# Graph attention with two residual norms: head 0's probabilities transposed in blocks by VectorE, the skip's bias added by GpSimd, output statistics one turn later

## The diff under test

In the turns 1 to 14 head 0's tiles go the way of those of heads 1 and 2: VectorE transposes their blocks, into the memory of `probT[3]`, which is free until slot 18, and 16 further DMAs per turn put them into `probT[0]`. ScalarE now copies both halves of the support's product out of PSUM (128x512 where it was 128x256), and the bias of the skip half is added once per graph by GpSimd, in SBUF, after its split of head 3. ScalarE empties x1T, q and k one slot earlier in its own order. The statistics of the output's norm are taken in slot 4 of the next turn, from y kept in two buffers, and the output is written at the end of that turn. `scrap` and the separate `head_scale` fall away to make room.

```diff
-MOVED = (1, 2)
+MOVED = (0, 1, 2)
+LATE_STATS2 = 4
+LATE_OUT, END_LATE_OUT = 19, 9
+AHEAD_JOBS = ("x1t", "q", "k")
...
+        self.emptied_at = {s - (name in AHEAD_JOBS and self.heads): name for s, name in self.job.items()}
...
-        scrap = sb("scrap", [P, N], BF16)
+        turned_0 = probT[H - 1][:].rearrange("p c (j x) -> p c j x", j=NB)
...
-        y2 = sb("y2", [P, NB, P])
+        y2 = [sb(f"y2_{i}", [P, NB, P]) for i in range(2)]
...
+            def move_head_0(t):
+                sp.wait_ge(s_blocks, t.block_no(FIRST_MOVED + NB))
+                sp.wait_ge(s_value, t.g)
+                sp.nop(nofuse=True)
+                for k, a in itertools.product(range(QS), range(QS)):
+                    c = (a + k) % QS
+                    sp.dma_start(probT[0][c * Q:(c + 1) * Q, a, :].rearrange("r (j x) -> r j x", j=NB),
+                                 turned_0[a * Q:(a + 1) * Q, c, :, :]).then_inc(s_moved_0, 16)
...
+                if t.moved:
+                    move_head_0(t)
                 if t.next:
                     load_f2(t, 3)
                 if t.moved:
                     move_pair(t)
...
                 if t.before.moved:
+                    pe.wait_ge(s_moved_0, moves(t.moved_turns))
                     pe.wait_ge(s_moved_pair, moves(t.moved_turns))
...
+                        elif h in t.before.moved:
+                            probs = probT[h][:, :, b * P:(b + 1) * P].rearrange("p a (i q) -> p i a q", i=NB)
...
-                    nc.scalar.copy(to[:, at:at + 2, :], into[:].rearrange("p (b n) -> p b n", b=2)[:, :, 0:P])\
-                        .then_inc(s_support, 1)
-                    return
+                    if t.prev:
+                        act.wait_ge(s_pre, t.g)
+                    op = nc.scalar.copy(to[:, at:at + 2, :], into[:].rearrange("p (b n) -> p b n", b=2))
...
-                    if s in t.job and t.job[s] in SCALAR_JOBS:
-                        side_out(t, t.job[s])
+                    if t.emptied_at.get(s) in SCALAR_JOBS:
+                        side_out(t, t.emptied_at[s])
...
-                            nc.scalar.activation(scrap[:], adj_sb[q][:, b, :], ACT.Identity,
+                            nc.scalar.activation(adj_sb[q][:, b, :], adj_sb[q][:, b, :], ACT.Identity,
...
-                into = turned[:, :, :, h - PAIR[0], :]
+                if h == 0 and i == 0:
+                    dve.wait_ge(s_value, t.g)
+                into = turned_0 if h == 0 else turned[:, :, :, h - PAIR[0], :]
...
-                    if t.job.get(s, "")[-3:-1] == "sp":
-                        bias_skip(t, t.job[s])
...
+                    if s == LATE_STATS2 and t.late_out:
+                        dve.wait_ge(*read(t.before, "o3"))
+                        if due(g - 3):
+                            dve.wait_ge(s_out, g - 3)
+                        row_stats(y2[1 - t.p], stats2, mean_var2, s_stats2, g - 2, range(NB))
...
+            def bias_skip(t, graph, names):
+                for name in names:
+                    pool.wait_ge(*read(t, name))
+                pool.wait_ge(s_bias, 1)
+                nc.gpsimd.tensor_tensor(skip[graph % 2], skip[graph % 2], bias_row[:].rearrange("p (o n) -> p o n", o=1)
+                                        .broadcast_to([P, NB, P]), ALU.add).then_inc(s_skip, 1)
...
                 if t.heads:
                     split(t, 3)
+                if t.next and t.heads:
+                    bias_skip(t, g + 1, ("sp0", "sp1"))
```

More of the change, by code:

```diff
@@ L108, in __init__ @@
         self.dense = 2 <= g <= GRAPHS + 1
+        self.late_out = 3 <= g <= GRAPHS
+        self.own_out = g >= GRAPHS
         self.later = SECOND_LATER if g == SECOND else LAST_LATER if g == GRAPHS else 0
@@ L127, in __init__ @@
             self.read_end[place] += 1
[L128 to L131, removed]
         self.base = before.base + NB * before.dense + H * NB * before.heads if before else 0
@@ L249, in build @@
         pairT = sb("pairT", [P, QS, NB, len(PAIR), P])
-        scrap = sb("scrap", [P, N], BF16)
+        turned_0 = probT[H - 1][:].rearrange("p c (j x) -> p c j x", j=NB)
         headsT_sb = sb("headsT_sb", [P, N])
         recip = sb("recip", [P, NB, H])
-        head_scale = sb("head_scale", [P, NB, H])
+        head_scale = recip
         stats = sb("stats", [P, NB, 6])
@@ L294, in build @@
         s_f2_all = [sem(f"f2_all_loaded{h}") for h in range(H)]
+        s_moved_0 = sem("head0_blocks_moved")
         s_moved_pair = sem("heads_1_and_2_blocks_moved")
@@ L322, in build @@
         s_lo = sem("w_lo_ready")
-        s_support = sem("support_copied")
+        s_skip = sem("skip_biased")
         s_bias = sem("bias_row_ready")
@@ L448, in _ @@
                     move_pair(t)
-                if t.dense:
-                    sp.wait_ge(s_out, g - 1)
+                for graph in [g - 3] * t.late_out + [g - 2] * t.own_out:
+                    sp.wait_ge(s_out, graph + 1)
                     sp.nop(nofuse=True)
-                    sp.dma_start(rows(out, g - 2), out_sb[:]).then_inc(s_stored, 16)
+                    sp.dma_start(rows(out, graph), out_sb[:]).then_inc(s_stored, 16)
             sp.wait_ge(s_stored, 16 * GRAPHS)
@@ L541, in side_job @@
                 elif place[:4] == "flip":
-                    pe.wait_ge(s_probT, t.flip_no(DENSE + NB - 1) + 1 if not t.heads else t.flip_no(FIRST_MOVED - (2 if place == "flip0" else 1)) + 1)
+                    pe.wait_ge(s_probT, t.flip_base + NB * t.dense - (1 if place == "flip0" and t.heads else 0))
                 if name == "f2":
@@ L614, in side_out @@
                     at = 2 * int(name[-1])
-                    to = support[t.p] if name[:5] == "first" else support[1 - t.p]
-                    nc.scalar.copy(to[:, at:at + 2, :], into[:].rearrange("p (b n) -> p b n", b=2)[:, :, 0:P])\
-                        .then_inc(s_support, 1)
-                    return
+                    to = xw[t.p] if name[:5] == "first" else xw[1 - t.p]
+                    if t.prev:
+                        act.wait_ge(s_pre, t.g)
+                    op = nc.scalar.copy(to[:, at:at + 2, :], into[:].rearrange("p (b n) -> p b n", b=2))
                 op.then_inc(s_read[t.place[name]], 1)
@@ L631, in write_out @@
                 for b in range(NB):
-                    op = nc.scalar.activation(out_sb[:, b, :], y2[:, b, :], ACT.Identity, scale=rstd2[:, b:b + 1],
+                    op = nc.scalar.activation(out_sb[:, b, :], y2[graph % 2][:, b, :], ACT.Identity, scale=rstd2[:, b:b + 1],
                                               bias=centre2[:, b:b + 1])
@@ L660, in copy_flipped @@
                         act.wait_ge(s_value, t.g)
+                    if t.group(s) == H - 1 and t.moved:
+                        act.wait_ge(s_moved_0, moves(t.moved_turns + 1))
                 h, i = t.group(s), s % NB
@@ L707, in _ @@
                         relu_v(t)
-                    if s == WRITE_OUT and t.dense:
+                    if s == (END_LATE_OUT if t.own_out else LATE_OUT) and t.late_out:
+                        write_out(g - 3)
+                    if s == WRITE_OUT and t.own_out:
                         write_out(g - 2)
@@ L831, in add_skip @@
                 dve.wait_ge(s_att, t.g)
-                for name in ("first_sp0", "first_sp1") if t.g == 1 else ("sp0", "sp1"):
-                    dve.wait_ge(*read(t.before if t.g == 1 else t.before.before, name))
+                dve.wait_ge(s_skip, t.g)
                 nc.vector.tensor_tensor(chain, chain, skip[1 - t.p], ALU.add).then_inc(s_pre, 1)
@@ L855, in scale_heads @@
                                         .broadcast_to([P, NB, H, D]), ALU.mult).then_inc(s_att, 1)
[L857 to L868, removed]
             def bias_v(t):
@@ L880, in dense_out @@
                 dve.wait_ge(s_side, t.side[name] + 1)
-                if i == 0 and due(t.g - 2):
-                    dve.wait_ge(s_out, t.g - 2)
+                if i == 0 and due(t.g - 3):
+                    dve.wait_ge(s_out, t.g - 3)
                 nc.vector.reciprocal(d_recip[:, i:i + 1], d_sums[:, i:i + 1]).then_inc(s_dinv, 1)
                 dve.wait_ge(s_dinv, NB * (t.g - 2) + i + 1)
-                nc.vector.scalar_tensor_tensor(out=y2[:, i, :], in0=bank(t, name)[:, 0:P], scalar=d_recip[:, i:i + 1],
+                nc.vector.scalar_tensor_tensor(out=y2[t.p][:, i, :], in0=bank(t, name)[:, 0:P], scalar=d_recip[:, i:i + 1],
                                                in1=x1[:, i, :], op0=ALU.mult, op1=ALU.add)\
@@ L962, in _ @@
                         head_scales(t)
+                    if s == LATE_STATS2 and t.late_out:
[3 more added lines that the diff above has]
+                        row_stats(y2[1 - t.p], stats2, mean_var2, s_stats2, g - 2, range(NB))
                     stats2_at = END_STATS2 if g == GRAPHS else STATS2
-                    if s in stats2_at and t.dense:
+                    if s in stats2_at and t.own_out:
```

(14 more changed lines are left out.)

## The program it belongs to

```python
# layer 0, per graph, H = 4 heads of D = 32
adj = where(all(adj == 0, axis=-1), 1e-6, adj)
support = (x @ weight) in heads                      # 512 x 32 per head
w = leaky_relu(f1 + f2, 0.2)                         # 512 x 512 per head
masked = w @ adj
attn = softmax(masked where masked != 0) else 0
out = attn @ support                                 # heads side by side
x1 = layernorm(x + tanh(out + bias + x @ proj_w.T + proj_b))

# layer 1, per graph, mask = adj
v, q, k = relu(x1 @ Wv.T + bv), relu(x1 @ Wq.T + bq), relu(x1 @ Wk.T + bk)
h = clip((q @ k.T) * mask, 0, 9e13) - 9e15 * (1 - mask)
y = layernorm(x1 + softmax(h) @ v)
```

## Baseline

| What | Before |
| --- | --- |
| time, median of 3 runs (lowest to highest) | 880.56 us (880.54 to 884.62) |
| profiled execution, its span | 879.43 us, 877.6 us |
| TensorE (PE) busy | 842.1 us (96%) |
| VectorE (DVE) busy | 665.9 us (76%) |
| ScalarE (ACT) busy | 663.0 us (76%) |
| GpSimd (POOL) busy | 552.1 us (63%) |
| share of PE in the chain that ended last | 86% |
| granted TensorE clock, mean | 0.992 |
| transposes on PE (L492) | 832 matmuls, 124.7 us |
| block transposes on DVE (L769) | 112, 705 ns each |
| copies of a transposed tile on ACT (L666) | 192, 574 ns each |
| skip's bias on DVE (L865) | 32, 421 and 425 ns each |
| idle of DVE before L749, ended by PE's scores | 119.7 us |

### Profiler output for the unedited kernel

How to read it: one execution, slowest core, us unless ns; L and a number is a source line. 1 busy time by engine, 2 the same in 40 slices (tenths; PEclk the granted TensorE clock), 3 DMA queues, 4 the chain that set the end, 5 groups by cost and what they waited for, 6 DMA issues and landing times.

```text
span 877.6 us, 15385 instructions
## 1 busy us (share of the span) xinstructions
PE 842.1 (96%) x4632; PEld 636.2 (72%) x4632; DVE 665.9 (76%) x1710; ACT 663.0 (76%) x1440; POOL 552.1 (63%) x434
## 2 busy tenths in 40 slices
PE   4999999999999999999999999999999999999975
PEld 2876777686877768777786877868686786868743
DVE  4665969688696968869696896869789696987554
ACT  5877787869878786876869787786977878697744
POOL 3766658575775857576586757748566685757110
PEclk9999999999999999999999999999999999999988
DMA  4231541735435262532536255262623416240000
GB/s 149 50 80 39 98 109 46 167 63 138 81 77 120 52 164 66 130 80 60 145 53 160 65 111 100 62 148 53 159 64 84 124 40 163 51 111 13 13 0 25
DMA packets 74098, 77.10 MB, mean 88 GB/s; under 512 B 6304, under 2 KB 56608, under 8 KB 74016
## 3 DMA queue, kind: packets, MB, share of 16 engines
q1 hardware_dynamic: 73584, 75.52, 38.0%
q10 hardware_dynamic: 432, 0.59, 0.2%
HBM read 41.55 MB, written 5.18 MB: 53 GB/s over the span
## 4 chain that ended last, share of the span: by engine, by line
PE 86%; DVE 2%; issue 1%; ACT 0%; POOL 0%; ACTq 0%; POOLq 0%; DVEq 0%
PE score L467 48%; PE flip L492 9%; PE headsT L510 6%; PE side L566 6%; PE score L478 6%; PE flip L558 3%; PE side L561 2%; PE side L550 1%; PE flip L550 1%; PE headsT L518 1%; PE flip L556 1%; PE score L566 1%; PE side L545 1%; PE side L558 0%; DVE d_max L784 0%
## 5 line engine op out<-in xcount | busy, mean ns | idle before, releaser
L467 PE MATMUL score<-adj_r,w_hi 128*128 128x512 f32 x1024 | 309.1, 423 | 2.9 <-DVE w_lo L801 2.8
L988 POOL TENSOR_TENSOR w_lo<-w,w_hi 128x1024 fp32r<-128x1024 f32 x126 | 301.7, 2394 | 10.3
L467 PE MATMUL score<-adj_r,w_lo 128*128 128x512 f32 x1024 | 276.5, 392 | 0.0
L650 ACT ACTIVATE prob<-neg_h,neg_max 128x512 f32<-128x512 f32 x256 | 184.2, 720 | 105.2 <-DVE neg_max L759 103.6
L749 DVE TENSOR_SCALAR zero_pen<-score 128x512 bf16<-128x512 f32 x256 | 171.6, 670 | 120.3 <-PE score L467 119.7
L467 PEld LDWEIGHTS score<-adj_r,w_hi 128*128 128x128 f32 x1024 | 181.3, 189 | 62.2 <-issue 29.7
L981 POOL CAST w_hi<-w 128x1024 fp32r<-128x1024 f32 x126 | 131.1, 1041 | 150.6 <-PE score L467 93.5
L467 PEld LDWEIGHTS score<-adj_r,w_lo 128*128 128x128 f32 x1024 | 192.3, 188 | 43.4
L759 DVE CUSTOM_DVE_ANT_0 neg_h<-score,zero_pen 128x512 f32<-128x512 f32 x256 | 177.0, 691 | 34.2 <-DVE zero_pen L749 0.7
L684 ACT ACTIVATE w<-f_all,f,row_scale 128x512 f32<-128x512 f32 x252 | 198.8, 809 | 0.0
L666 ACT COPY probT<-flip 128x512 f32<-128x512 f32 x192 | 110.1, 574 | 44.4 <-PE flip L492 44.2
(11 more groups left out here) (107 smaller groups left out, 839.2 us busy)
## 6 DMA issues: line engine op xcount, KB each, us to landing
pairT<-turned SPq DMA_DIRECT2D x224, 128.0 KB, 2.3
adj_sb<-in_adj SPq DMA_DIRECT2D x15, 1024.0 KB, 7.0
f_all<-f_rows_dram SPq DMA_DIRECT2D x60, 256.0 KB, 8.2
xT_sb<-in_xT SPq DMA_DIRECT2D x16, 256.0 KB, 8.5
x_sb<-in_x SPq DMA_DIRECT2D x16, 256.0 KB, 2.9
out<-out_sb SPq DMA_DIRECT2D x16, 256.0 KB, 2.6
f_rows_dram<-f_rows SPq DMA_DIRECT2D x15, 64.0 KB, 6.3
adj_sb<-in_adj ACTq DMA_DIRECT2D x2, 256.0 KB, 7.1
```

The lines of the kernel that those rows point to most:

```text
L467: mm = nc.tensor.matmul(score[s % RING][:], part[:, b, i * P:(i + 1) * P], adj_r[t.p][:, b, :], start=(part is w_hi[k] and b == 0), stop=( ...
L650: op = nc.scalar.activation(prob[s % RING][:], neg_h[s % RING][:], ACT.Exp, scale=-1.0, bias=neg_max[t.p][:, i, h:h + 1], accum_out=sums[t ...
L988: nc.gpsimd.tensor_tensor(w_lo[h % 2][:, part, :], w[h % 2][:, part, :], w_hi[h % 2][:, part, :].bitcast(F32), ALU.subtract).then_inc(s_lo, 1)
```

## Measured

Change in run time: +1.2%.

The changed kernel took 891.96 us (median; 891.01 to 892.91) beside 881.62 us for the kernel before on the same chip, a ratio of 1.0121 with a 95% interval of 1.0102 to 1.014. It was forecast to take 857 us, and it became slower. The profiled execution has a span of 891.1 us at a granted TensorE clock of 0.988.

The account below looks back on a forecast made before the run. TensorE was taken to set the pace, busy for 842.1 of 877.6 us. From 880.56 us, 25.8 us of transposes came off and 2 us of waits were added: 857 us, range 851 to 868 us.

Parts of the forecast that it names:

- the allowance of 2 us for waits at the dense slots: Dense slots: TensorE waits 2 us in all because VectorE is later there; four score buffers let TensorE run ahead.
- What a transpose costs: Head 0's tiles on TensorE: slots of 2.39 us with a transpose, 1.93 without; 0.46 us per tile, 25.8 us for 56.
- VectorE's load: VectorE per turn: four more block transposes, 2.5 us, less two bias additions, 0.8 us; net 1.7 us, caught up during head products.
- The strongest way to the other side: Twelve slots: VectorE falls behind for good, TensorE waits for masked tiles, 14 turns lengthen by 24 us, 904 us; slower: chance 0.06.

## Review

### Why the prediction was wrong

The forecast said that TensorE sets the pace, that four transposes per turn less are worth 25.8 us, that VectorE's additional 1.7 us per turn would find room, and that 2 us in all would be lost to waits of TensorE at the dense slots: 857 us. Measured were 891.96 us, 10 us more than before.

**Main cause.** In the dense slots (the first four of a turn) TensorE now loses 2.4 us per turn, 0.69 us at the transpose of tile 18 and 1.72 us at that of tile 19 (a tile is named by its slot; these two are transposed in dense slots 1 and 2 of the next turn). It waits for ScalarE to copy the transposed tiles 16 and 17 out of PSUM. Two delays add up in ScalarE's order: it gets VectorE's masks late, and the change put the 1.63 us of writing the output in front of the copy of tile 17. With the output written in slot 12 the kernel took 880.07 us; with the output left in place and an operation of VectorE cut from 1.65 to 0.33 us, 880.23 us; with both, 867.89 us and no wait at those transposes. Each of the two is worth 12 us, together 24 us. With both out of the way the kernel is 13.5 us faster than the one before (881.41 us beside it); up to 4 us of this may be the shorter operation's own, which also held up two turns of the kernel before and was not tried there.

**The step that failed** is the allowance of 2 us for waits at the dense slots. It counted VectorE against TensorE, with four score buffers between them, and left out ScalarE, whose program order stands between the two. It was a matter of 2.4 us in each of twelve turns, 29 us, not of 2 us in all. In that sum the output's new place in slot 19 wasn't looked at: with head 0 back on TensorE and all else as changed, that place still made the turn 52.1 us long where it had been 51.4, and the kernel 886.13 us.

**What a transpose costs was right, but not all four came back.** 0.46 us per tile was forecast; three of a turn's four tiles gave 0.45 us each. The first gave nothing: behind it in TensorE's order stands a product of the dense layer into the one side buffer, which now waits (0.24 us by the trace) until VectorE has emptied the buffer, and starts no earlier in the turn than before. The transpose had filled this time. So 1.35 us per turn came back and not 1.84 us.

**VectorE's load was mis-sized.** Counted were 2.5 us of block transposes less 0.8 us of bias, 1.7 us per turn. Not counted was that VectorE then meets GpSimd: the four-element operation on the row sums took 1.65 us in the median where it had taken 0.165 us, and it ended as GpSimd's 2.40 us subtraction did. That is 1.5 us, almost as much again as the 1.7 us forecast. Counted from a job that TensorE does once per turn, the subtraction now starts at 17.6 us where it was 18.9, moved forward as TensorE's slots there are (by 1.4 us), and VectorE's operation at 18.3 us where it was 18.8: it used to start 0.1 us before the subtraction and now starts 0.8 us behind it. In two of the sixteen turns of the kernel before it was behind it as well, and these are the two turns of over 53 us. In the trace before, a mean of 436 ns for this operation on four numbers, whose usual length was 0.165 us, was there to be read.

**The strongest way to the other side** was said to be VectorE falling behind for good in twelve slots, 904 us. It was half right: VectorE does fall behind, and 12 us came back when its standstill beside GpSimd was taken away, but it catches up in every turn (3.7 us idle at the head products and the tile behind them). What reached TensorE was ScalarE's copy, not a missing mask. The added block transposes by themselves, with the standstill and the output out of the way, cost TensorE no wait in the dense slots.

Between 867.89 us, the time with both edits, and the forecast lie 10.9 us. By estimate from the traces, the missing first transpose is 14 x 0.45 = 6.3 us of it and the waits for the last block DMAs at the head products 5.4 us; on the other side stand the 4.3 us of the two long turns before. Neither was tried alone, and the sum does not close, so this part stays open.

### What to carry to other kernels

When work is taken off the engine that sets the pace, every engine between its results and its next input gets less time: follow one tile through all of them in their program orders, and look at what stands in front of the operation that frees a buffer. A filler that was harmless in one slot (here the writing of the output) goes where its engine sits idle, not where a double buffer is about to be emptied. A mean that is too long for its shape (436 ns on four numbers in the trace before) can tell of a collision in some of the turns, which a shift of a microsecond can turn into one in nearly all of them.

### What the runs showed of the hardware

A VectorE operation on 128x4 numbers, both operands in SBUF, stood still until a GpSimd operation ended. VectorE and GpSimd in the changed kernel:

```profile
459.10 1.72 DVE L946 TENSOR_SCALAR row_zero<-rowsum 128x4 f32<-128x4 f32 x1
```

```profile
458.38 2.40 POOL L1003 TENSOR_TENSOR w_lo<-w,w_hi 128x1024 fp32r<-128x1024 f32 x1
```

It ended at 460.82, 0.04 us after the subtraction (460.78). In most turns of the kernel before, the same operation started 0.1 us ahead of the subtraction and took 0.16 us:

```profile
454.01 0.16 DVE L938 TENSOR_SCALAR row_zero<-rowsum 128x4 f32<-128x4 f32 x1
```

```profile
452.98 1.05 POOL L981 CAST w_hi<-w 128x1024 fp32r<-128x1024 f32 x1
454.11 2.41 POOL L988 TENSOR_TENSOR w_lo<-w,w_hi 128x1024 fp32r<-128x1024 f32 x1
```

A cast of GpSimd did the same: in the kernel with head 0 back on TensorE the operation started 0.13 us behind the start of a cast of 1.03 us and took 0.93 us, to 0.03 us after the cast's end.

```profile
454.49 0.93 DVE L941 TENSOR_SCALAR row_zero<-rowsum 128x4 f32<-128x4 f32 x1
```

```profile
454.36 1.03 POOL L991 CAST w_hi<-w 128x1024 fp32r<-128x1024 f32 x1
```

VectorE's block transposes (705 ns in the mean in both kernels, none over 712 ns) and its masking that reads PSUM (670 and 667 ns) kept their length beside GpSimd's, and the same operation done one column at a time did not stand still, 0.33 us for four. The Trainium skill, "SBUF — State Buffer", section "Who interferes with whom", says that a VectorE operation in a mode that uses two ports, as a tensor_scalar between operands in SBUF can, and a GpSimd operation exclude each other, and that the later one waits for the whole of the other. With that rule the trace agrees: the operation took 1.65 us in the median in place of 0.165 us, and ended with GpSimd's. That single columns escape, the runs here show.

Issuing the 16 DMAs for the blocks of heads 1 and 2 holds the sync queue for some 10 us, in the kernel before as well (10.0 to 11.4 us in its turns). The changed kernel with the output in slot 12 and the operation done by columns, its issues of one turn from that queue:

```profile
409.55 10.58 SPq L411 DMA_DIRECT2D pairT<-turned  x16
```

The sixteen issues last 10.58 us, to 420.13, and the head products, which need the last of them landed, begin at 422.17 after 0.51 us of idle. With the turn shorter, this is the next wait that TensorE meets.
